# A Mamba layer with a feed-forward block: the outer product on TensorE moved ahead of the side work of its slot

## The diff under test

In slot 0 of an even step t of a pair in `on_x`, TensorE's order was: y rows of t-2 and t-1, side work of slot 0, then, in slot 1, the outer product of t and the side work of slot 1. Now the outer product stands directly behind the y rows, and the side work of both slots behind it. The exponents (`exponents`, L1348) stay where they were, at the start of the odd step. No other engine's program is changed.

```diff
                     if i == 0 and t % 2 == 0 and t:
                         y_row(t - 2)
                         y_row(t - 1)
-                    if i and t in on_x:
+                    if i == 0 and t in on_x:
                         add_inputs(t)
                     for stage, x, j in plans[c].get(SLOTS * (t % TB) + i, ()):
                         behind(x, stage, j)
                         before(x, stage, j)
```

## What the kernel has to compute

```python
xn = x * rsqrt(mean(x * x) + 1e-06) * norm_w
xn = xn * sigmoid((xn @ select_proj_w.T + select_proj_b) * select_gate)
delta, B_ssm, C_ssm = split(xn @ x_proj_w.T)
delta = softplus(delta @ dt_proj_w.T + dt_proj_b)
A = -exp(A_log)
def step(h, inp):
    dt, bt, ct, xt = inp
    h = exp(dt[:, :, None] * A) * h + (dt * xt)[:, :, None] * bt[:, None, :]
    y = einsum('bdn,bn->bd', h, ct)
    return h, y
x = layernorm(x + (y + x * D_param) @ out_proj_w.T)
x = layernorm(x + (silu(x @ w_gate.T) * (x @ w_up.T)) @ w_down.T)
```

## The kernel as it stood

| | before |
|---|---|
| median of 3 runs | 2782.92 us |
| the profiled execution, its own time | 2790.65 us |
| its span in the trace | 2788.8 us |
| TensorE (PE) busy | 2432.3 us, 87% |
| VectorE (DVE) busy | 2480.8 us, 89% |
| ScalarE (ACT) busy | 1735.5 us, 62% |
| GpSimd (POOL) busy | 891.6 us, 32% |
| TensorE weight loads (PEld) | 1342.1 us, 48% |
| DMA moved, mean | 588.00 MB, 211 GB/s |
| chain that ended last | PE 49%, DVE 19%, issue 15%, ACT 14% |

### Its profile

The page is one execution under the profiler, slowest core; times in us unless marked ns, Lnnn a source line. Parts: engine busy times, 40 slices in busy tenths (PEclk is TensorE's granted clock), DMA queues, the critical chain, the costliest instruction groups (busy, mean ns, idle before and its releaser), DMA issues.

```text
span 2788.8 us, 51274 instructions
## 1 busy us (share of the span) xinstructions
PE 2432.3 (87%) x17428; PEld 1342.1 (48%) x17428; DVE 2480.8 (89%) x3796; ACT 1735.5 (62%) x2350; POOL 891.6 (32%) x838
## 2 busy tenths in 40 slices
PE   7767679998899988989889898898989988899898
PEld 4322235554455544545445453454535545465557
DVE  6999989998998998999989889899989988988892
ACT  5555366665766666666667757667576655665653
POOL 2343323432334322342223422244223432233320
PEclk8999999999999999999999999999999999999999
DMA  5667666666666765667656675576766656777784
GB/s 168 213 213 235 215 201 199 219 209 219 199 208 209 242 227 156 206 204 248 216 170 219 205 243 195 172 224 216 229 195 199 215 192 208 222 229 236 228 274 158
DMA packets 308275, 588.00 MB, mean 211 GB/s; under 512 B 43370, under 2 KB 59956, under 8 KB 308020
## 3 DMA queue, kind: packets, MB, share of 16 engines
q1 hardware_dynamic: 251828, 449.34, 50.9%
q10 hardware_dynamic: 56192, 135.38, 14.4%
HBM read 565.88 MB, written 18.71 MB: 210 GB/s over the span
## 4 chain that ended last, share of the span: by engine, by line
PE 49%; DVE 19%; issue 15%; ACT 14%; DMA 2%; ACTq 1%; DVEq 0%; SPq 0%
PE banks L1182 18%; PE banks L1435 11%; DVE h L796 11%; PE banks L1348 7%; PE banks L1324 6%; ACT a L1120 5%; DVE banks L774 5%; PE banks L1418 3%; ACT L839 2%; DVE m_sb L774 1%; DVE h L794 1%; DMA U<-in_xT 1%; PE banks L1272 1%; PE banks L1276 1%; ACT L1085 1%
## 5 line engine op out<-in xcount | busy, mean ns | idle before, releaser
L774 DVE TENSOR_TENSOR banks<-a,h 128x512 f32<-128x512 f32 x1670 | 1156.6, 726 | 33.6 <-ACT h L1137 16.5
L1120 ACT ACTIVATE a<-banks 128x2048 f32<-128x2048 f32 x512 | 961.0, 1877 | 268.4 <-PE banks L1348 195.3
L661 POOL TENSOR_TENSOR dexp<-spread,dt 128x512 f32<-128x512 f32 x512 | 538.0, 1051 | 1520.6 <-DVE banks L774 1467.0
L1435 PE MATMUL banks<-h,cz 128*32 128x512 f32 x4096 | 734.1, 621 | 173.4 <-DVE h L796 147.3
L1348 PE MATMUL banks<-dexp,A 32*128 32x256 f32 x8192 | 628.5, 409 | 110.1 <-ACT a L1120 109.8
L796 DVE SCALAR_TENSOR_TENSOR h<-u_bc,BCt,banks 128x512 f32<-128x512 f32 x942 | 696.8, 740 | 0.2 <-PE banks L1435 0.2
L1137 ACT ACTIVATE h<-banks 128x512 f32<-128x512 f32 x378 | 225.9, 598 | 635.4 <-DVE m_sb L774 598.1
L1348 PEld LDWEIGHTS banks<-dexp,A 32*128 32x128 f32 x8192 | 408.0, 190 | 275.6 <-ACT a L1120 208.5
L1182 PE MATMUL banks<-vT,w_ring 128*128 128x256 f32 x1792 | 451.9, 395 | 15.7 <-ACT up L1087 15.2
L774 DVE TENSOR_TENSOR m_sb<-a,banks 128x512 f32<-128x512 f32 x378 | 258.0, 683 | 204.7 <-PE banks L1418 204.4
L1182 PEld LDWEIGHTS banks<-vT,w_ring 128*128 128x128 f32 x1792 | 325.1, 191 | 172.6 <-issue 104.7
(11 more groups left out here) (194 smaller groups left out, 1616.6 us busy)
## 6 DMA issues: line engine op xcount, KB each, us to landing
u_bc<-u_scratch SPq DMA_DIRECT2D x1021, 256.0 KB, 4.0
v_bc<-u_scratch SPq DMA_DIRECT2D x643, 256.0 KB, 4.0
w_ring<-in_gu_w ACTq DMA_DIRECT2D x112, 512.0 KB, 4.9
w_ring<-in_down_w ACTq DMA_DIRECT2D x56, 512.0 KB, 4.6
a<-in_gu_w ACTq DMA_DIRECT2D x16, 512.0 KB, 5.3
x_scratch<-U ACTq DMA_DIRECT2D x21, 384.0 KB, 5.7
x_row<-x_scratch SPq DMA_DIRECT2D x378, 11.2 KB
a<-in_down_w ACTq DMA_DIRECT2D x8, 512.0 KB, 4.8
```

The lines of the kernel that those rows point to most:

```text
L661: e.tensor_tensor(dexp[:, q % E_RING, :, :, :], spread[:, :].unsqueeze(1).unsqueeze(1).to_broadcast(shape), by_step[:, :, first:first + BS ...
L774: e.tensor_tensor(dst, a[:, blk % A_RING, b, s, :], src, ALU.mult).then_inc(s_m, 1)
L1120: e.activation(dst.rearrange("p b t (x j) -> p x (b t) j", j=GP), src.rearrange("p g (i r j) -> p (g i) r j", i=PAIR, j=GP), ACT.Exp, scal ...
L1435: last = e.matmul(y_ps[group * GP:(group + 1) * GP, :], cz[:, first:first + GP], h[:, t % H_RING, b * D:(b + 1) * D], start=i == 0, stop=i ...
```

## On the chip

Run time stayed within half a per cent, down by 0.36%.

| | before | after |
|---|---|---|
| median of 20 runs each | 2786.38 us | 2775.36 us |
| ratio, 95% interval | | 0.9964 (0.9948 to 0.9980) |
| profiled execution, its own time / span | 2790.65 / 2788.8 us | 2776.08 / 2774.3 us |
| mean granted clock of TensorE | 0.972 | 0.958 |
| time at half clock, 2 x (1 - clock) x span | 156 us | 233 us |

The change gains 10 us by the ratio (0.36% of 2786; the medians lie 11 us apart), where 55 us were forecast. The granted clock has two levels, 1.2 and 2.4 GHz; a mean of 0.958 over 2774.3 us is 233 us at the lower one.

The account below looks back on a forecast made before the run. TensorE and VectorE were taken as nearly level, neither alone the bound, each stopping for the other. 85 us back from TensorE's stops for h less 30 us of new stops is 55 us: 2783 - 55 = 2728 us, range 2690 to 2778.

Parts of the forecast that it names:

- What lies where: Main loop, 330 us from 1370: TensorE busy 297.0, VectorE 299.1; each stops for the other, side work delaying the outer product.
- VectorE's 204 us of waits: VectorE's 164 stops for TensorE's outer product (L1418), 204.4 us, were to shrink to about 70 us.
- TensorE's stops for h: TensorE's 188 stops in front of its y rows, 147.3 us, were to shrink, giving back some 85 us.
- the prediction's way to a slower kernel: Side work held behind the outer product's wait, ScalarE gets banks later, its stops of TensorE grow: 2805 us; slower 0.13.
- The new stop of TensorE for VectorE's product: Behind the y rows TensorE waits for VectorE's product: 0.3 us in perhaps 100 pairs, 30 us idle.

## Looking back

### Why the prediction was right in direction and five times too large

- **What lies where.** It said that VectorE and TensorE are level and stop for each other, and that side work (the matmuls of projections and feed-forward block) between y rows and outer product makes VectorE wait. Right: in the 157 pairs that hold such work VectorE's wait fell from 152 to 47 us.
- **The size of that, missed.** It put VectorE's 204 us of waits down to 70. Measured: 166 us. It took one pair for all 378 and didn't count that only 157 have the work that is moved. In the other 221 the wait rose from 53 to 120 us. Of this rise 50 us lie in the 81 pairs directly behind one of the 157 (4 to 53 us), since TensorE then had two stages of side work, exponents and y rows, 6.2 us, between two outer products that VectorE wants 4.9 us apart. With 54 feed-forward stages thinned to a quarter or a half, these waits were 20 us instead of 52, and moving the outer product (in steps 16 to 127 of each chunk) brought 69 us; with the full work it brought 31 to 37.
- **TensorE's stops for h** were to give back 85 us. They gave 57 (147 to 91), while the stops for ScalarE in front of the exponents grew by 38 us (110 to 147 us). That growth was named only in the prediction's way to a slower kernel and wasn't in the sum. In all, TensorE's idle time (span less busy) didn't fall: 356.5 us before and after.
- **VectorE's waits for ScalarE's copy of h** weren't in the sum either. They rose from 16.5 to 35.4 us, half of what VectorE gained at the outer product.
- **The new stop of TensorE for VectorE's product**, put at 30 us, was hardly there: 13.8 us before, 16.7 after.
- **What was not in the sum at all: TensorE's clock, the main cause of the shortfall.** The mean granted clock went from 0.972 to 0.958, 77 us more at 1.2 GHz instead of 2.4. The change turned short stops of TensorE, at steps 8 and 15 of each chunk of 128, into stops of 2.5 and 3.2 us. At 23 of the 28 stops over 2 us that the changed kernel has (10 before) the clock fell to half in the stop or within 2 us behind it. The changed kernel with 30 useless products put into the stops at these two steps, and nothing else altered, took 2750.47 us, ratio 0.9856, beside 0.9964 without: 30 us. The change in steps 16 to 127 alone took 2754.39 us (0.9868); in steps 0 to 15 alone 2802.86 us (1.0057), slower than before.

So by the ratios the new order is worth some 40 us at nearly the clock of before (ratio 0.9856, 1.44% of 2785), and the clock takes 30 of them, 19 to 41 by the intervals. Forecast 55, measured 10: of the 45 us between, 30 are the clock, and the other 15 are put down here to the waits that came back. That the two add up like this is an estimate: the filled kernel's clock, 0.969, is not quite that of before, and thinning the work behind the 157 pairs brought 32 to 38 us more (69 instead of 31 to 37), as much as the clock took.

The Trainium skill, "TensorE: Matmul & The Clock Gate", section "Terms", puts the penalty of time at the reduced clock at that time multiplied by (1 - K/N), a half here. An estimate by it: 77 us cost 38 us. The 20 runs of the changed kernel agree in size: their times and clocks go together (correlation -0.86) at 2.4 us per 0.001 of clock, and 0.001 is 5.5 us at half clock, so 0.44 us for each. The same page of the Trainium skill, section "HAM oscillation — how this bites in real kernels", tells of a kernel that loses its clock again and again because TensorE waits, there for DMA, between bursts. The run with the filled stops shows a like cause here, with waits of 2.5 and 3.2 us for ScalarE.

### What to carry to other kernels

Before costing a reordering, count how many turns of the loop hold the work that it moves, and follow that work to the next wait: with two engines level, a wait of one comes back a turn later if the other has no room. Look at where TensorE's idle time is gathered, not only at its sum: here the sum stayed at 356.5 us, but more of it lay in stops over 2 us, and that cost 30 us of clock. A reordering can be worth having in most of a period and not in a part of it. If such a stop can't be moved, some matmuls of zeros into a bank that is open anyway can hold the clock, as they did here.

### What the runs showed of the hardware

The granted clock fell in a long stop of TensorE or within 2 us behind it, so the slow matmuls are those right behind the stop: the clock fell at about 1380.0, in the stop of 2.47 us, and the four matmuls at 1380.70 took 3.78 us, where they take 1.98 us at full clock. Of 28 stops over 2 us in the changed kernel 23 had such a fall, of 98 stops of 0.7 to 1.5 us in the kernel before 11. Matmuls with an all-zero stationary matrix kept the clock up: with them the stretches of steps 8 to 15 shown above were granted 1.00, where without them they had 0.83 and 0.84.
